# A mixture-of-experts kernel: four down-weight buffers instead of six, and a combine stage with silu in small tiles

### What is the reference?

```python
x = L0_attn_hidden_states
xn = _layernorm(x, axis=-1)
s = _L0_attn_ref(xn, ...)                 # random-feature attention, projected by Wo
g = _silu(_L0_ffn_ref(xn, ...))           # mixture of experts
x = x + s * g

def _L0_ffn_ref(x, Wsh_up, Wsh_down, Wrt_up, Wrt_down, W_router):
    xt = x.reshape(B * S, H)              # H = 2048
    sh_mid = gelu(einsum('th,ehd->ted', xt, Wsh_up))     # 2 shared experts, 1024 wide
    shared_out = einsum('ted,edh->th', sh_mid, Wsh_down)
    probs = softmax(xt @ W_router)
    top_v, top_i = top_k(probs, 2)
    gate = sum(one_hot(top_i, 16) * top_v[..., None], axis=1)
    rt_mid = gelu(einsum('th,ehd->ted', xt, Wrt_up))     # 16 routed experts
    return shared_out + einsum('ted,edh->th', rt_mid * gate[:, :, None], Wrt_down)
```

### What was edited?

The down-weight tiles `wdn_b` get four buffers instead of six, and `s_u` four instead of two. `ot_b` goes. The silu is done in pieces of 128x128 into two small buffers `g_sb`, in the order in which the combine uses them, instead of over all of `acc_tb` into `mids`. In the combine VectorE no longer copies the transposed product to `ot_b`: it adds each chunk from PSUM to `xb_b` directly, and so waits for `xb_b` ahead of the chunks of a row block. A wait of the next token block's gelu on the combine goes, and a wait of VectorE on the silu ahead of the next down stage comes in.

```diff
-    wdn_b = [sb3(f"wdn_b{i}", [128, 1024], BF16) for i in range(6)]
+    wdn_b = [sb3(f"wdn_b{i}", [128, 1024], BF16) for i in range(4)]
...
-    ot_b = sb3("ot_b", [128, HID], BF16)
+    g_sb = [sb3(f"g_sb{i}", [128, 128], BF16) for i in range(2)]
     xb_b = sb3("xb_b", [128, HID], F32)
     of_b = [sb3(f"of_b{i}", [128, HID], F32) for i in range(2)]
-    s_u = [sb3(f"s_u{i}", [128, HID], BF16) for i in range(2)]
+    s_u = [sb3(f"s_u{i}", [128, HID], BF16) for i in range(4)]
...
                 for i in range(MCN * EG):
                     mc, e3 = divmod(i, EG)
                     e = eg * EG + e3
-                    if i >= 6:
-                        wt(g, "G", "mT", dn_mT0 + ((i - 6) // EG) * NCH + NCH)
+                    if i >= 4:
+                        wt(g, "G", "mT", dn_mT0 + ((i - 4) // EG) * NCH + NCH)
                     else:
                         wt(g, "G", "mT", dn_mT0)
-                    sname = f"dd{i % 6}"
-                    inc(g.dma_start(out=wdn_b[i % 6][:], in_=wdn_d[e, mc]),
+                    sname = f"dd{i % 4}"
+                    inc(g.dma_start(out=wdn_b[i % 4][:], in_=wdn_d[e, mc]),
                         sname, 16)
...
-            wt(s, "S", "cV", ffn_cV)
-            for mc in range(MCN):
-                wt(s, "S", "cS", cnt["cS"])
-                inc(s.activation(out=mids[:, mc * TB:(mc + 1) * TB],
-                                 in_=acc_tb[:, mc * TB:(mc + 1) * TB],
-                                 func=AF.Silu), "cS")
+            wt(s, "S", "cV", ffn_cV)
+            for u in range(GTB):
+                for mc in range(MCN):
+                    j = u * MCN + mc
+                    if j >= 2:
+                        uj, mj = divmod(j - 2, MCN)
+                        wt(s, "S", "cV", cb_cV0 + uj * CBV + 2 * mj + 1)
+                    wt(s, "S", "cS", cnt["cS"])
+                    inc(s.activation(
+                        out=g_sb[j % 2][:],
+                        in_=acc_tb[:, mc * TB + u * 128:
+                                   mc * TB + u * 128 + 128],
+                        func=AF.Silu), "cS")
...
-            wt(v, "V", "cS", silu_cS)
             for u in range(GTB):
                 wt(v, "V", *sul[u])
-                for mc in range(MCN):
-                    j = u * MCN + mc - 2
-                    if j >= 0:
-                        wt(v, "V", "mT", cb_mT0 + j + 1)
-                    wt(v, "V", "cV", cnt["cV"])
-                    inc(v.tensor_mul(sgb_b[mc % 2][:],
-                                     s_u[u % 2][:, mc * 128:(mc + 1) * 128],
-                                     mids[:, mc * TB + u * 128:
-                                          mc * TB + u * 128 + 128]), "cV")
-                    wt(v, "V", "mT", cb_mT0 + u * MCN + mc + 1)
-                    wt(v, "V", "cV", cnt["cV"])
-                    inc(v.tensor_copy(ot_b[:, mc * 128:(mc + 1) * 128],
-                                      pbh[6 + mc % 2][:, 0:128]), "cV")
                 wt(v, "V", "dxb", xbl[u])
...
-                wt(v, "V", "cV", cnt["cV"])
-                inc(v.tensor_add(of_b[u % 2][:], xb_b[:], ot_b[:]),
-                    "cV")
+                for mc in range(MCN):
+                    j = u * MCN + mc
+                    jt = j - 2
+                    if jt >= 0:
+                        wt(v, "V", "mT", cb_mT0 + jt + 1)
+                    wt(v, "V", "cS", cb_cS0 + j + 1)
+                    wt(v, "V", "cV", cnt["cV"])
+                    inc(v.tensor_mul(sgb_b[mc % 2][:],
+                                     s_u[u % 4][:, mc * 128:(mc + 1) * 128],
+                                     g_sb[j % 2][:]), "cV")
+                    wt(v, "V", "mT", cb_mT0 + j + 1)
+                    wt(v, "V", "cV", cnt["cV"])
+                    inc(v.tensor_add(of_b[u % 2][:, mc * 128:(mc + 1) * 128],
+                                     xb_b[:, mc * 128:(mc + 1) * 128],
+                                     pbh[6 + mc % 2][:, 0:128]), "cV")
```

More of the change, by code:

```diff
@@ L36 @@
 SEM_NAMES = (["mT", "cV", "cS", "cP", "dCY", "dCG", "dsp", "dxt", "dgr", "dst",
-              "dxb", "dou", "dou1", "dat", "dcc", "dst1", "dwi0", "dwi1"]
+              "dxb", "dou", "dou1", "dat", "dcc", "dst1", "dst2", "dst3",
+              "dwi0", "dwi1"]
              + [f"dx{i}" for i in range(2)] + [f"dg{i}" for i in range(2)]
@@ L997, in build_program, with _ @@
             grow_dS = cnt["dgr"]
-            gel_extra = caps.get(f"cbV{tb - 1}") if eg == 0 else None
             @blk.scalar
-            def _(s, tb=tb, eg=eg, up_mT0=up_mT0, gel_extra=gel_extra):
-                if gel_extra is not None:
-                    wt(s, "S", "cV", gel_extra)
+            def _(s, tb=tb, eg=eg, up_mT0=up_mT0):
                 for i in range(EG * DCN):
@@ L1093, in _ @@
                                     pb[4 + idx % 2][:, 0:CH],
-                                    wdn_b[(mc * EG + e3) % 6][:,
+                                    wdn_b[(mc * EG + e3) % 4][:,
                                           dc * 128:(dc + 1) * 128],
@@ L1103, in _ @@
             def _(v, tb=tb, eg=eg, dn_mT0=dn_mT0):
+                if eg == 0 and tb >= 1:
+                    wt(v, "V", "cS", caps[f"siluEnd{tb - 1}"])
                 for mc in range(MCN):
@@ L1119, in build_program @@
             emit_rt_mm(tb + 1, ffn_cV)
-        @blk.scalar
-        def _(s, tb=tb, ffn_cV=ffn_cV):
-            wt(s, "S", "cV", ffn_cV)
-            for mc in range(MCN):
-                wt(s, "S", "cS", cnt["cS"])
-                inc(s.activation(out=mids[:, mc * TB:(mc + 1) * TB],
-                                 in_=acc_tb[:, mc * TB:(mc + 1) * TB],
-                                 func=AF.Silu), "cS")
-        silu_cS = cnt["cS"]
         cb_cV0 = cnt["cV"]
         cb_mT0 = cnt["mT"]
+        cb_cS0 = cnt["cS"]
         cb_d = {0: cnt["dou"], 1: cnt["dou1"]}
-        CBV = MCN * 2 + 1
+        CBV = MCN * 2
+        SQS = ["dst", "dst1", "dst2", "dst3"]
         xbl = []
@@ L1138, in build_program, with _ @@
         oul = []
+        @blk.scalar
+        def _(s, tb=tb, ffn_cV=ffn_cV, cb_cV0=cb_cV0):
+            wt(s, "S", "cV", ffn_cV)
[11 more added lines that the diff above has]
+                        func=AF.Silu), "cS")
+        caps[f"siluEnd{tb}"] = cnt["cS"]
         @blk.sync
@@ L1143, in _ @@
             for u in range(GTB):
-                if u >= 2:
+                if u >= 4:
                     wt(y, "Y", "cV",
-                       cb_cV0 + (u - 2) * CBV + 2 * MCN - 1)
-                sq_ = "dst" if u % 2 == 0 else "dst1"
-                inc(y.dma_start(out=s_u[u % 2][:],
+                       cb_cV0 + (u - 4) * CBV + 2 * MCN - 1)
+                sq_ = SQS[u % 4]
+                inc(y.dma_start(out=s_u[u % 4][:],
                                 in_=bass.AP(s_dram.tensor, tb * TB + u * 128,
@@ L1176, in _ @@
         @blk.vector
-        def _(v, tb=tb, cb_mT0=cb_mT0, silu_cS=silu_cS, xbl=xbl, sul=sul,
+        def _(v, tb=tb, cb_mT0=cb_mT0, cb_cS0=cb_cS0, xbl=xbl, sul=sul,
               oul=oul, cb_d=cb_d):
-            wt(v, "V", "cS", silu_cS)
             for u in range(GTB):
                 wt(v, "V", *sul[u])
-                for mc in range(MCN):
-                    j = u * MCN + mc - 2
-                    if j >= 0:
-                        wt(v, "V", "mT", cb_mT0 + j + 1)
-                    wt(v, "V", "cV", cnt["cV"])
-                    inc(v.tensor_mul(sgb_b[mc % 2][:],
-                                     s_u[u % 2][:, mc * 128:(mc + 1) * 128],
-                                     mids[:, mc * TB + u * 128:
-                                          mc * TB + u * 128 + 128]), "cV")
-                    wt(v, "V", "mT", cb_mT0 + u * MCN + mc + 1)
-                    wt(v, "V", "cV", cnt["cV"])
-                    inc(v.tensor_copy(ot_b[:, mc * 128:(mc + 1) * 128],
-                                      pbh[6 + mc % 2][:, 0:128]), "cV")
                 wt(v, "V", "dxb", xbl[u])
```

### What did one profiled run look like?

How to read it: one execution, slowest core, us unless ns; L and a number is a source line. 1 busy time by engine, 2 the same in 40 slices (tenths; PEclk the granted TensorE clock), 3 DMA queues, 4 the chain that set the end, 5 groups by cost and what they waited for, 6 DMA issues and landing times.

```text
span 6784.5 us, 62836 instructions; the slowest of 8 cores (6759.1 to 6784.5 us)
## 1 busy us (share of the span) xinstructions
PE 5132.3 (76%) x22920; PEld 2277.5 (34%) x23362; DVE 1601.9 (24%) x2200; ACT 1398.2 (21%) x1651; POOL 785.2 (12%) x1256
## 2 busy tenths in 40 slices
PE   2276565525669989899898986299989898989881
PEld 1132222202234434344343433144434343434330
DVE  4418566670000011110202022401020202010114
ACT  4437685771111010101010001010101010000110
POOL 0023222220001101010101000001010101101010
PEclk9998787757889999999999998599999999999995
DMA  5574545407744434344443443344344343444333
GB/s 156 163 136 71 74 70 75 53 10 112 146 102 72 70 65 72 63 74 73 64 72 62 72 101 63 104 72 72 69 70 71 65 72 64 71 78 72 64 61 112
DMA packets 449563, 543.40 MB, mean 80 GB/s; under 512 B 284912, under 2 KB 301552, under 8 KB 440816
## 3 DMA queue, kind: packets, MB, share of 16 engines
q0 software_dynamic: 152640, 404.90, 35.6%
q1 hardware_dynamic: 296624, 134.46, 8.8%
HBM read 891.61 MB, written 50.33 MB: 139 GB/s over the span
## 4 chain that ended last, share of the span: by engine, by line
PE 66%; DVE 16%; ACT 6%; DMA 5%; issue 4%; SPq 2%; DVEq 1%; ACTq 0%; POOL 0%; POOLq 0%
PE pb L1092 29%; PE pb L956 29%; DVE mids L1054 4%; DVE nsq_b L579 4%; PE pb L775 2%; ACT attn_st L708 2%; PE pb L645 1%; PE pb L368 1%; SPq L745 1%; SPq L720 1%; PE pb L1215 1%; DVE un_b L584 1%; DMA wup_b<-wup 1%; DMA xn_st<-xn_scr 1%; DVE sgb_b L1187 1%
## 5 line engine op out<-in xcount | busy, mean ns | idle before, releaser
L956 PE MATMUL pb<-xn_tb,wup_b 128*128 128x512 bf16 x9032 | 2013.5, 383 | 128.2 <-DMA wup_b<-wup 58.2
L1092 PE MATMUL pb<-mids,wdn_b 128*128 128x512 bf16 x9030 | 2008.6, 383 | 118.8 <-DVE mids L1054 99.8
L956 PEld LDWEIGHTS pb<-xn_tb,wup_b 128*128 128x128 bf16 x9216 | 905.1, 99 | 1235.9 <-issue 178.2
L1092 PEld LDWEIGHTS pb<-mids,wdn_b 128*128 128x128 bf16 x9216 | 907.3, 99 | 1220.7 <-issue 153.2
L1054 DVE TENSOR_TENSOR mids<-mids,pb 128x4096 bf16<-128x4096 bf16 x64 | 282.9, 4421 | 1757.5 <-ACT mids L1013 1746.7
L1013 ACT ACTIVATE mids<-pb 128x512 bf16<-128x512 f32 x576 | 344.0, 597 | 1604.8 <-PE pb L956 1575.8
L1114 DVE TENSOR_TENSOR acc_tb<-acc_tb,pb 128x512 f32<-128x512 f32 x320 | 220.1, 688 | 1478.1 <-PE pb L1092 1469.1
L1072 POOL DMA_DIRECT2D wdn_b<-wdn x576 | 305.5, 544 | 1955.6 <-PE pb L1092 1536.0
L645 PE MATMUL pb<-xn_st,wbuf 128*128 128x512 bf16 x1500 | 396.9, 423 | 92.9 <-DMA xn_st<-xn_scr 77.9
L1013 ACT ACT_TABLE_LOAD x12 | 15.4, 1283 | 2058.7 <-PE pb L956 2058.7
L941 POOL DMA_DIRECT2D wup_b<-wup x288 | 152.1, 529 | 2264.4 <-PE pb L956 1803.6
(11 more groups left out here) (101 smaller groups left out, 2560.2 us busy)
## 6 DMA issues: line engine op xcount, KB each, us to landing
wup_b<-wup POOLq DMA_DIRECT2D x288, 512.0 KB, 5.1
wdn_b<-wdn POOLq DMA_DIRECT2D x576, 256.0 KB, 5.4
wbuf<-wq POOLq DMA_DIRECT2D x64, 512.0 KB, 5.8
wbuf<-wo POOLq DMA_DIRECT2D x64, 512.0 KB, 6.2
x_tm<-x SPq DMA_DIRECT2D x16, 1024.0 KB, 8.1
x_tm<-xs SPq DMA_DIRECT2D x16, 1024.0 KB, 6.9
wbuf<-wk POOLq DMA_DIRECT2D x32, 512.0 KB, 5.3
wbuf<-wv POOLq DMA_DIRECT2D x32, 512.0 KB, 5.4
```

The costliest lines, as they stand in the source:

```text
L956: ins = t.matmul(pb[k % 2][:, 0:CH], wup_b[i % 2][:, kc * 128:(kc + 1) * 128], xn_tb[:, kc * TB + n * CH:kc * TB + (n + 1) * CH], start=(k ...
L1092: ins = t.matmul(pb[4 + idx % 2][:, 0:CH], wdn_b[(mc * EG + e3) % 6][:, dc * 128:(dc + 1) * 128], mids[:, e3 * DCN * TB + dc * TB + n * CH ...
```

### How long did it take before?

| what | value |
|---|---|
| time, median of 2 runs | 7157.38 us (7147.88 to 7166.87) |
| the profiled execution's own time | 6785.59 us |
| its span, slowest core | 6784.5 us |
| TensorE matmul busy | 5132.3 us, 76% of the span |
| VectorE busy | 1601.9 us, 24% |
| ScalarE busy | 1398.2 us, 21% |
| up matmuls, line 956 | 2013.5 us busy |
| down matmuls, line 1092 | 2008.6 us busy |
| chain that ended last | TensorE 66%, VectorE 16%, ScalarE 6%, DMA 5% of the span |
| granted TensorE clock, mean of each core | 0.883 to 0.885 |

### Did it help?

Slower: a run takes 22.6% more time than it did.

The changed kernel took 8502.79 us, median of 11 runs (8316.88 to 8825.14), beside 7080.28 us for the kernel before (10 runs, 6784.98 to 7342.67). In part of the executions one die (four cores), or both, ran at a lower granted clock, which lengthens the medians of both kernels; every comparison from here on is between executions, or dies, where that was not so. The ratio is then 1.2261, 95% interval 1.2237 to 1.2285, and the two profiled executions took 8320.22 us against 6785.59 us, so +1534.6 us.

What follows compares the result with a forecast made beforehand. The prediction took the down projection as bound by TensorE, the combine by a serial VectorE, TensorE, VectorE chain. 1067 + 427 + 21 = +1515 us on 7157 us gave 8672 us, predicted as 8670 us, range 8250 to 9000 us.

Steps and rivals of the forecast that it cites:

- The pauses: Down stages: TensorE idles 5.9 us for two late weight tiles at 180 chunk boundaries, +1067 us.
- The clock: Down matmuls behind each pause: the granted clock comes back late, 2.4 us a boundary, +427 us.
- The combine: Combine: silu and additions gain, the wait for xb_b loses; net +21 us.
- -36 for the silu: Combine: silu in small pieces overlaps, saving about 18 us twice, -36 us.
- -37 for the 2.29 us additions: Combine: the 2.29 us additions closing row blocks go into the loop, 16 times, -37 us.
- +94 for the input rows that became a wait: Combine: single buffer xb_b, needed at a row block's start, shows 6.7 us of landing 14 times, +94 us.
- The way to a time that is not slower: Down stages: late tiles land during the chunk before, no pause, about 7180 us; chance within 2% 0.03, faster 0.01.

### Why was the prediction right?

**The main cause.** The cut from six to four down-weight buffers made the kernel slower. With four buffers and nothing else changed, one core took 8276.2 us, where the same core took 6768.4 us before and 8306.6 us with the whole change; with the whole change but six buffers, the fastest run took 6823.03 us, beside 6786.36 us before. Three tiles are needed at once and only one of the next three fits in a fourth buffer, so two loads start when TensorE has run out of work.

**The pauses.** The prediction counted 180 pauses of 5.9 us, +1067 us. On core 1 the wait of the down matmuls for their weights went from 8.9 to 1097.6 us, +1088.7 us, or 6.0 us a pause. The price held by luck, because two errors in it cancel, as the pause ahead of the chunk at 2200.35 us in the trace after shows: from the chunk's end (2200.35 - 5.92 = 2194.43 us) to the first issue (2194.97 us) it is 0.54 us, which was left out; 0.53 us later comes the second issue, and the 4.85 us that remain for landing are less than the 5.4 us that were counted.

**The clock.** It added 2.4 us at each pause for matmuls at the lower of the clock's two levels, +427 us, taken from a stretch of the attention phase where TensorE had paused for 4.02 us. Measured: 2447.3 - 2014.9 = +432.4 us busy for the same 9216 matmuls. That the clock is the reason, and not the fresh tiles, is shown by a run of the four buffers alone with the pauses filled by matmuls whose result nobody reads: the granted clock from 2200 to 2300 us was 1.00 instead of 0.83, the down matmuls went from 2437.1 to 2061.5 us and the core from 8276.2 to 7884.8 us, while the tiles came no sooner. That gives back 375.6 of the 422.2 us that the down matmuls had lost to the four buffers; for the other 46.6 us no run shows the cause.

The mechanism was right, but that its size came so close is in part luck, for it was read from one row. Some 15 us earlier in the same stretch of the attention phase a pause as long was followed by fewer slow matmuls:

```profile
617.01 0.38 PE L632 MATMUL pb<-un_b,rt_sb 128*64 128x512 bf16 x1 [4.03 <-DVE rrA L595]
...
617.75 5.08 PE L645 MATMUL pb<-xn_st,wbuf 128*128 128x512 bf16 x16
```

By that row a pause would have cost 5.08 - 3.45 = 1.6 us, and 180 of them some 293 us.

The Trainium skill's page "TensorE: Matmul & The Clock Gate", section "HAM oscillation — how this bites in real kernels", tells of a kernel whose wait for a transfer ahead of each tile sends the clock to half, so that every tile starts slow. The trace agrees, with matmuls every 0.43 us behind a pause and every 0.21 us later in the same chunk.

**The combine.** The forecast was +21 us: -36 for the silu, -37 for the 2.29 us additions at the end of each row block, +94 for the input rows that became a wait. Measured from the traces: +39.6 us. The first two came as counted (the wait for the silu fell from 20.22 to 1.91 us, and the additions are gone), and the third was 98.1 us; a run with a second buffer for the input rows had no such wait and was 97.6 us faster than the changed kernel. The term left out is the loop: an addition from PSUM takes 0.286 us where the copy took 0.225 us, 256 x 0.061 = +16 us. That term is worked out from these two durations; no run takes it by itself.

**The sum.** +1515 us was forecast and +1534.6 us measured between the two profiled executions. The predicted time of 8670 us was 167 us above the measured median: it added the sum to a median of two runs, 7157 us, that lay well above the profiled execution (6785.59 us) from which every term had been read. The gap was in the table of the kernel before: 6785.59 + 1515 = 8300.6 us, against 8320.22 us in the profiled execution after.

**The other side.** The way to a time that is not slower, that the late tiles land under the chunk before, could not happen: the issues wait for that chunk's end (2194.97 us against 2194.43 us).

### What carries over to other kernels?

Count buffers in what one step needs at once: with three tiles a step, six buffers hid a load here and four showed it at every step, 6.0 us each. The Trainium skill's page "DMA: Bandwidth & Descriptors", section "Rules for kernel authors", asks for the transfer to be issued early and awaited late. The trace shows the price of the opposite. A pause of TensorE can cost more than its length (here 2.4 us more on 6.0, as a mean), so price both from rows of the same trace, and from several of them: two pauses of 4.0 us gave 1.6 and 2.4 us. When an operand moves from the end of a loop to its start, look at when its single buffer is refilled: that wait, 98.1 us, took back more than the 73 us that the combine was counted to win.

### What was not expected of the hardware?

Work whose result nobody reads made the kernel faster. With 24 more matmuls in each pause of the kernel with four buffers, a core took 7884.8 instead of 8276.2 us, 391 us less, and the granted clock from 2200 to 2300 us stayed at 1.00, over pauses of 0.55 and 0.68 us too. The added matmuls cost little: they and the wait that was left took 1108.8 us, where the wait alone had taken 1078.4 us.

After nearly equal pauses in the changed kernel the lower level did not reach equally far into the chunk: after 5.92 us idle the matmuls kept their 0.43 us rhythm for 3.3 us (2200.35 to 2203.61), after 5.84 us idle for 5.8 us (2218.25 to 2224.09), so the chunks took 12.06 and 13.33 us. The two pauses differ in when the clock fell: the granted clock was on average 0.69 over the first (2194.40 to 2200.30 us) and 0.91 over the second (2212.50 to 2218.20 us), so in the second it fell later, and less of the stretch at the lower level was over when the tiles had landed.
